# Four per-engine order lists of a fused four-layer graph kernel are replaced

## What was changed

The lists `PE_ORDER`, `DVE_ORDER`, `ACT_ORDER` and `POOL_ORDER` are replaced. The step functions, the tiles, the loads and the semaphores are the same. Two warm-up products are added (`warm:9`, `warm:10`); every other step occurs once in either version. The longest moves: on VectorE `mask_of:0` goes from the start to behind `v0:0`; `h_var:0` stands ahead of `px_low:2`; on ScalarE `r_a:1` stands ahead of `r_sq:0`, `r_sq:1` ahead of `uv_raw`, `adjTm_of:3` goes forward from near the end, `ATd_of:3` back from the middle; on GpSimd each `xb_of` stands ahead of its `sq_sum`, and `scale0:0` ahead of the squares of pair 2; on TensorE `py:0` stands ahead of `ya:1`, and `S_product:0` comes behind two more warm-up products.

```diff
 CORES = 8
 GROUP = 2
 PE_ORDER = """
-    warm:0 warm:1 warm:2 warm:3 warm:4 S_product:0 warm:5 warm:6 warm:7 D_rows:0 S_product:1 px:0 D_rows:1 warm:8
-    ha:0 px:1 hb:0 g_sum ha:1 ya:0 yb:0 S_product:2 b_sum hb:1 D_rows:2 S_product:3 ss:0 px:2 D_rows:3 qk_product
-    ha:2 wa_product hb:2 px:3 ya:1 py:0 ha:3 yb:1 ss:1 hb:3 ya:2 py:1 x1T:0 yb:2 ss:2 ya:3 x1T:1 wh:0 py:2 yb:3 ss:3
-    wh1_rows:0 wh:1 x1T:2 py:3 wh1_rows:1 hp:0 wh:2 x1T:3 wh1_rows:2 hp:1 wh:3 nx:0 wh1_rows:3 hp:2 agg:0 nx:1 hp:3
-    agg:1 nx:2 agg:2 nx:3 z:0 x3T:0 agg:3 u:0 x3T:1 z:1 x3T:2 wrows:0 z:2 u:1 u:2 wrows:1 p_sum:0 v:0 p_sum:1
-    wrows:2 x3T:3 z:3 v:1 u:3 p_sum:2 v:2 wrows:3 v:3 p_sum:3
+    warm:0 warm:1 warm:2 warm:3 warm:4 warm:5 warm:6 S_product:0 warm:7 warm:8 S_product:1 D_rows:0 px:0 warm:9
+    warm:10 D_rows:1 ha:0 px:1 hb:0 g_sum ha:1 ya:0 S_product:2 yb:0 b_sum hb:1 D_rows:2 S_product:3 ss:0 px:2
+    D_rows:3 qk_product ha:2 hb:2 px:3 wa_product py:0 ya:1 yb:1 ss:1 ha:3 hb:3 py:1 x1T:0 ya:2 yb:2 ss:2 wh:0 ya:3
+    py:2 x1T:1 yb:3 ss:3 wh1_rows:0 wh:1 x1T:2 py:3 wh1_rows:1 hp:0 wh:2 x1T:3 wh1_rows:2 hp:1 wh:3 nx:0 wh1_rows:3
+    hp:2 agg:0 nx:1 hp:3 agg:1 nx:2 agg:2 nx:3 z:0 x3T:0 agg:3 u:0 x3T:1 z:1 x3T:2 z:2 wrows:0 u:1 u:2 p_sum:0
+    wrows:1 v:0 p_sum:1 x3T:3 wrows:2 z:3 v:1 u:3 p_sum:2 v:2 wrows:3 v:3 p_sum:3
 """
 DVE_ORDER = """
-    const mask_of:0 HT_of:0 B_inv:0 HTB_dve:0 weights_of:0 HT_of:1 B_inv:1 HTB_dve:1 D_inv:0 D_inv:1 px_scaled
-    PT_first PT_of:1 W1_low g_parts px_low:1 HT_of:2 weights_of:1 B_inv:2 W2_center b_parts b2_halved HT_of:3
-    B_inv:3 D_inv:2 PT_of:2 D_inv:3 degrees px_low:2 r_high_a:1 h_var:0 PT_of:3 r_high_b:1 wa_cols y_of:0 r_low_a:1
-    r_high_b:2 r_high_a:2 px_low:3 v0:0 r_high_a:3 r_low_a:2 h_var:1 norm0:0 mask_of:1 r_low_a:3 y_of:1 r_high_b:3
-    v0:1 norm0:1 h_var:2 y_of:2 v0:2 h_var:3 e_mask:0 norm0:2 y_of:3 e_rec:0 v0:3 e_mask:1 v1_pos:0 norm0:3 e_rec:1
-    v1:0 e_mask:2 smask_cols norm1:0 v1_pos:1 e_rec:2 v1:1 e_mask:3 v1_pos:2 norm1:1 e_rec:3 v1:2 agg_b:0 v1_pos:3
-    norm1:2 v1:3 agg_b:1 v2_stat:0 norm1:3 norm2:0 agg_b:2 v2_stat:1 x3_low:0 v2_stat:2 norm2:1 agg_b:3 norm2:2 uz:0
-    x3_low:1 w_max:0 x3_low:2 v2_stat:3 uz:1 norm2:3 w_max:1 p_of:0 uz:2 v3:0 p_of:1 x3_low:3 w_max:2 norm3:0 v3:1
-    uz:3 p_of:2 norm3:1 w_max:3 v3:2 p_of:3 v3:3 norm3:2 norm3:3
+    const HT_of:0 weights_of:0 B_inv:0 HTB_dve:0 HT_of:1 B_inv:1 HTB_dve:1 D_inv:0 D_inv:1 px_scaled PT_of:1 W1_low
+    g_parts px_low:1 HT_of:2 weights_of:1 B_inv:2 W2_center b_parts b2_halved D_inv:2 HT_of:3 B_inv:3 PT_of:2
+    D_inv:3 PT_of:3 h_var:0 px_low:2 PT_first r_high_a:1 y_of:0 r_low_a:1 r_high_b:1 degrees v0:0 mask_of:0
+    r_high_b:2 px_low:3 wa_cols h_var:1 r_high_a:2 norm0:0 r_low_a:2 y_of:1 v0:1 r_high_b:3 r_high_a:3 mask_of:1
+    r_low_a:3 h_var:2 norm0:1 y_of:2 v0:2 h_var:3 e_mask:0 norm0:2 y_of:3 e_rec:0 v0:3 smask_cols e_mask:1 v1_pos:0
+    norm0:3 e_rec:1 v1:0 e_mask:2 norm1:0 v1_pos:1 e_rec:2 v1:1 e_mask:3 v1_pos:2 norm1:1 e_rec:3 v1:2 agg_b:0
+    v1_pos:3 norm1:2 v1:3 agg_b:1 v2_stat:0 norm1:3 agg_b:2 norm2:0 v2_stat:1 x3_low:0 v2_stat:2 norm2:1 agg_b:3
+    norm2:2 uz:0 x3_low:1 x3_low:2 v2_stat:3 w_max:0 uz:1 norm2:3 p_of:0 w_max:1 uz:2 v3:0 w_max:2 x3_low:3 p_of:1
+    norm3:0 v3:1 uz:3 p_of:2 norm3:1 w_max:3 v3:2 p_of:3 v3:3 norm3:2 norm3:3
 """
 ACT_ORDER = """
-    table S_of:0 S_of:1 D_row_copy W1_high r_a:0 px_high:1 r_b:0 r_sq:0 S_of:2 W2_high beta_row r_a:1 S_of:3
-    adjTm_of:0 adjTm_of:1 h_mean2:0 px_high:2 r_b:1 uv_raw r_sq:1 adjTm_of:2 r_a:2 r_b:2 px_high:3 ATd_of:0 r_sq:2
-    r_a:3 h_mean2:1 r_b:3 norm0:0 r_sq:3 ATd_of:1 x1_copy:0 norm0:1 h_mean2:2 x1_copy:1 ATd_of:2 ATd_of:3 UV_high
-    wh_cols:0 h_mean2:3 score_of:0 norm0:2 e_exp:0 wh_cols:1 x1_copy:2 wh_scaled:0 score_of:1 h_exp:0 e_exp:1
-    norm0:3 wh_cols:2 wh_scaled:1 x1_copy:3 score_of:2 h_exp:1 e_exp:2 norm1:0 wh_cols:3 wh_scaled:2 nx_copy:0
-    score_of:3 h_exp:2 e_exp:3 norm1:1 wh_scaled:3 nx_copy:1 h_exp:3 norm1:2 tanh:0 nx_copy:2 tanh:1 norm1:3 norm2:0
-    nx_copy:3 tanh:2 x3_high:0 z_of:0 norm2:1 norm2:2 x3_high:1 tanh:3 z_of:1 x3_high:2 e_col:0 z_of:2 e_col:1
-    norm2:3 adjTm_of:3 x3_high:3 z_of:3 e_col:2 norm3:0 norm3:1 e_col:3 norm3:2
+    table S_of:0 S_of:1 D_row_copy W1_high r_a:0 px_high:1 r_b:0 r_a:1 r_sq:0 S_of:2 W2_high beta_row adjTm_of:0
+    S_of:3 adjTm_of:1 h_mean2:0 r_b:1 px_high:2 r_sq:1 uv_raw r_b:2 r_a:2 px_high:3 r_sq:2 ATd_of:0 h_mean2:1
+    UV_high r_a:3 ATd_of:1 norm0:0 x1_copy:0 r_b:3 h_mean2:2 adjTm_of:2 adjTm_of:3 r_sq:3 norm0:1 x1_copy:1
+    wh_cols:0 h_mean2:3 score_of:0 norm0:2 e_exp:0 wh_cols:1 ATd_of:2 wh_scaled:0 x1_copy:2 score_of:1 h_exp:0
+    e_exp:1 norm0:3 wh_cols:2 wh_scaled:1 x1_copy:3 score_of:2 h_exp:1 e_exp:2 norm1:0 wh_cols:3 wh_scaled:2
+    nx_copy:0 score_of:3 h_exp:2 e_exp:3 norm1:1 wh_scaled:3 nx_copy:1 h_exp:3 norm1:2 tanh:0 nx_copy:2 tanh:1
+    ATd_of:3 norm1:3 norm2:0 tanh:2 nx_copy:3 x3_high:0 z_of:0 norm2:1 tanh:3 norm2:2 x3_high:1 z_of:1 x3_high:2
+    z_of:2 e_col:0 e_col:1 norm2:3 x3_high:3 z_of:3 norm3:0 e_col:2 norm3:1 e_col:3 norm3:2
 """
 POOL_ORDER = """
-    identity AT_of:0 HTB_of:2 sq_sum:0 HTB_of:3 W2_low xb_of:0 h_rstd:0 sq_sum:1 deg_rsqrt xb_of:1 r_low_b:1
-    sq_sum:2 scale0:0 h_rstd:1 r_low_b:2 AT_of:1 xb_of:2 scale0:1 r_low_b:3 h_rstd:2 sq_sum:3 xb_of:3 scale0:2
+    identity HTB_of:2 AT_of:0 sq_sum:0 HTB_of:3 W2_low xb_of:0 h_rstd:0 xb_of:1 sq_sum:1 r_low_b:1 deg_rsqrt
+    scale0:0 r_low_b:2 h_rstd:1 xb_of:2 sq_sum:2 AT_of:1 scale0:1 r_low_b:3 h_rstd:2 xb_of:3 sq_sum:3 scale0:2
     h_rstd:3 UV_low scale0:3 scale1:0 scale1:1 scale1:2 v2:0 scale1:3 scale2:0 v2:1 v2:2 scale2:1 scale2:2 v2:3
     scale2:3 scale3:0 scale3:1 scale3:2 scale3:3
 """
```

## The program it belongs to

```python
H = (adj != 0)
w = adj.reshape(N, -1)[:, :C]                      # first row
hconv = lambda x, W, b: Dn * H @ (Be * (H.T @ (x @ W.T))) + b
h = layer_norm(relu(hconv(x, W1, b1)), gamma, beta)     # layer 0, D_hidden 512
x = layernorm(x + hconv(h, W2, b2) + x)
Wh = x @ W                                         # layer 1, graph attention
att = softmax(where(adj > 0.5, leaky_relu(Wh1 + Wh2.T, 0.2), -9e15), axis=1)
x = layernorm(x + elu(att @ Wh))
x = layernorm(x + tanh(gcn_norm(adj) @ (x @ W) + b))    # layer 2
q, k = split(x @ Wqk); v = x @ Wv                  # layer 3
w = sum(q * (adj @ k), -1) / sqrt(256)
x = layernorm(x + softmax(w)[:, None] * v)
```

## Baseline

| | |
|---|---|
| time, median of 3 runs | 106.31 us (105.86 to 106.86) |
| the profiled execution's own time | 105.67 us |
| its span, slowest core (core 4) | 103.2 us (other cores 99.7 to 101.6) |
| busy TensorE / VectorE / ScalarE / GpSimd | 90.8 / 75.1 / 56.5 / 55.9 us |
| DMA, mean | 55 GB/s |
| chain that ended last, by engine | GpSimd 33%, VectorE 19%, TensorE 12%, DMA 11%, ScalarE 10%, issue 7% |

### Profiler output for the unedited kernel

How to read it: one execution, slowest core, us unless ns; L and a number is a source line. 1 busy time by engine, 2 the same in 40 slices (tenths; PEclk the granted TensorE clock), 3 DMA queues, 4 the chain that set the end, 5 groups by cost and what they waited for, 6 DMA issues and landing times.

```text
span 103.2 us, 1896 instructions; the slowest of 8 cores (99.7 to 103.2 us)
## 1 busy us (share of the span) xinstructions
PE 90.8 (88%) x582; PEld 81.2 (79%) x582; DVE 75.1 (73%) x274; ACT 56.5 (55%) x142; POOL 55.9 (54%) x104
## 2 busy tenths in 40 slices
PE   5998982999999999899999999998899999999200
PEld 4788861989999999799896869887789889999200
DVE  1584709992477667972666979899689888999970
ACT  5016156008986761844939999995574763643020
POOL 2020000725959999999999622434979254134450
PEclk9999999999999999999999999999999999999965
DMA  2889998983000000000000000000000000004214
GB/s 79 122 211 111 238 267 141 190 287 100 0 0 0 0 0 10 0 0 0 0 10 0 0 0 0 3 0 0 0 0 0 6 0 0 0 6 102 102 61 142
DMA packets 5017, 5.64 MB, mean 55 GB/s; under 512 B 1168, under 2 KB 3728, under 8 KB 5008
## 3 DMA queue, kind: packets, MB, share of 16 engines
q1 hardware_dynamic: 5008, 5.52, 22.7%
HBM read 4.47 MB, written 1.05 MB: 54 GB/s over the span
## 4 chain that ended last, share of the span: by engine, by line
POOL 33%; DVE 19%; PE 12%; DMA 11%; ACT 10%; issue 7%; SPq 3%; POOLq 1%; DVEq 0%; ACTq 0%
DMA raw_w<-in_w_t 11%; POOL rstd L1080 6%; DVE bn L725 4%; POOL r_lo L1023 4%; POOL VY L1055 4%; POOL xb L1050 4%; PE ps L473 3%; PE ps L346 3%; POOL VY L1100 2%; DVE VY L841 2%; DVE X L744 2%; POOL vare L1076 2%; POOL dinv L1044 2%; ACT VY L973 2%; PE ps L389 2%
## 5 line engine op out<-in xcount | busy, mean ns | idle before, releaser
L987 ACT ACTIVATE X<-VY,nmr,rstd 128x256 f32<-128x256 f32 x15 | 9.0, 602 | 10.9 <-POOL nmr L1083 10.9
L1076 POOL TENSOR_TENSOR vare<-mv,eps 128x2 f32<-128x2 f32 x15 | 3.6, 237 | 16.6 <-DVE mv L729 16.6
L725 DVE BATCH_NORM_STATS2 bn<-VY 128x6 f32<-128x256 f32 x32 | 12.0, 414 | 0.4 <-POOL VY L1100 0.4
L1080 POOL TENSOR_TENSOR rstd<-vare,neg_half 128x2 f32<-128x2 f32 x15 | 10.5, 701 | 0.0
L922 ACT ACTIVATE r<-ps,b_sb 128x256 f32<-128x256 f32 x16 | 6.7, 473 | 6.7 <-PE ps L352 3.4
L744 DVE TENSOR_SCALAR X<-VY,mv,rstd 128x256 f32<-128x256 f32 x17 | 6.9, 407 | 3.7 <-POOL rstd L1080 3.0
L346 PE MATMUL ps<-wuv_hi,FT_hi 128*128 128x256 f32 x32 | 9.6, 299 | 0.0
L346 PE MATMUL ps<-wuv_hi,FT_lo 128*128 128x256 f32 x32 | 9.0, 281 | 0.0
L346 PE MATMUL ps<-wuv_lo,FT_hi 128*128 128x256 f32 x32 | 9.0, 281 | 0.0
L1032 POOL TENSOR_TENSOR HTB<-HT,Binv 128x256 f32<-128x256 f32 x2 | 1.2, 614 | 14.2 <-DVE Binv L659 14.2
L882 ACT ACTIVATE S<-ps 128x256 f32<-128x256 f32 x4 | 1.5, 384 | 12.8 <-PE ps L405 12.8
(11 more groups left out here) (144 smaller groups left out, 292.9 us busy)
## 6 DMA issues: line engine op xcount, KB each, us to landing
raw_w<-in_w_t SPq DMA_DIRECT2D x2, 512.0 KB, 9.3
out_x<-X SPq DMA_DIRECT2D x3, 256.0 KB, 2.6
adj_run<-in_adj_t SPq DMA_DIRECT2D x2, 256.0 KB, 7.3
X<-in_x SPq DMA_DIRECT2D x2, 256.0 KB, 7.8
X<-in_x SPq DMA_DIRECT2D x1, 512.0 KB, 9.9
raw_qk_t<-in_wqk_t SPq DMA_DIRECT2D x1, 512.0 KB, 8.7
raw_gat_t<-in_gat_w_t SPq DMA_DIRECT2D x1, 256.0 KB, 8.4
raw_gat<-in_gat_w SPq DMA_DIRECT2D x1, 256.0 KB, 8.9
```

The lines of the kernel that those rows point to most:

```text
L725: T.bn_stats(bn6[:, layer, g, q, :], V[:, g, q, :]).then_inc(s_bn[layer], 1)
L987: A(X[:, g, q, :], V[:, g, q, :], ACT.Identity, scale=rstd[:, layer, g, q:q + 1], bias=nmr[:, layer, g, q:q + 1]).then_inc(s_xna[layer], 1)
L1076: P.tensor_tensor(vare[:, layer, g, :], mv[:, layer, g, :, 1], eps[:], ALU.add).then_inc(s_vare[layer], 1)
L1080: P.tensor_tensor(rstd[:, layer, g, :], vare[:, layer, g, :], neg_half[:, 0:G], ALU.pow).then_inc(s_rstd[layer], 1)
```

## Measured

Run time went down by 1.2%.

The changed kernel took 105.48 us (median of 21 runs, 103.94 to 107.40), the kernel before on the same chips 106.15 us (21 runs, 105.15 to 107.28). The ratio is 0.9882 with a 95% interval of 0.9844 to 0.9920. It compares only executions in which neither group of four cores is slowed at a lower granted TensorE clock and which lie within 1.5% of the fastest; the two medians hold all of them, which is why they lie closer together. In microseconds the ratio is about 1.25 us (0.0118 x 106.15).

The account below looks back on a forecast made before the run. GpSimd's nearly gapless work from about 31 to 57 us was taken as the bound; removing idle time gave 106.31 - 1.1 = 105.2 us, front and back counted zero. Predicted 105.3 us, range 104.1 to 106.7 us.

Parts of the forecast that it names:

- The two extra warm-up products and the later first S product: At the front on TensorE: they fall into slack ahead of the landing of W2 and count nothing.
- First gap: Start of GpSimd's long work: 0.97 us idle for pair 0's variance column, removed by VectorE writing it earlier.
- Second gap: Start of GpSimd's long work: 0.27 us idle for ScalarE's square of pair 1, filled by pair 1's b2 addition.
- The gaps as a sum of two: Start of GpSimd's work: closing the 0.97 us and 0.27 us gaps gives about 1.1 us in all.
- Pair 0 some 3 us earlier, pairs 1 to 3 by about 1.1 us: Pairs after GpSimd's long work: pair 0 goes on some 3 us earlier, pairs 1 to 3 gain about 1.1 us.
- Pair 3's scaling: Fourth pair's last scaling, 58.15 us, behind a 0.79 us gap: hangs on GpSimd's chain, not the last weights' low part.
- The back: Late part of the kernel: order changed less, ScalarE mostly waiting for GpSimd, counted zero.
- The strongest way to the other side: ScalarE, late: pair 3's adjacency scaling (0.69 us) and queue waits cost 1.5 us more than the front gives; 106.7 us.

## Review

### Why the prediction was right, and where its sum was only right in total

The prediction was 105.3 us, from a gain of 1.1 us (its own sum, 106.31 - 1.1, is 105.2 us); measured were 105.48 us and a ratio of 0.9882, about 1.25 us. The direction, the place and the kind of cause held: idle time taken out of GpSimd's row of work. How the parts add up did not.

**The main cause.** GpSimd has 25 us of work in a row, from the variance of the first pair to the low part of the last weights, and in the kernel before it stood idle 0.97 us at the head of it, for a small column that VectorE wrote behind two operations that were not urgent. The new VectorE list writes the column first. With that column put back in the changed kernel (and with it one product of VectorE, 0.41 us, that had stood close behind), the gap was 1.29 us, the time 1.0009 of before (0.9974 to 1.0043) and the stretch from the centering of W2 to GpSimd's last root 81.17 us, as in the kernel before; the changed kernel has 79.90 us. So the column's place is necessary. It is not sufficient: with it alone moved in the kernel before, the stretch was 81.04 us against 81.17 us, for the gap came back as 1.06 us in front of the next operation, which waits for a square by ScalarE. With the b2 addition moved into that gap as well it was 80.63 us, and with the square of pair 2 taken from behind a scaling that waits for GpSimd 80.25 us, at a time of 0.9875 of before (0.9818 to 0.9932). The gain is the opening of three gates in a row, and the three moves carry 0.92 of its 1.27 us. From W2's low part on GpSimd to the low part of the last weights they give all of it: 29.92 us before, 29.11 us in the changed kernel, 29.08 us with the three moves. The rest, 0.15 us ahead of that part and 0.24 us at the back, comes from other moves; none was tried alone.

Point by point:

- *The two extra warm-up products and the later first S product fall into slack ahead of the landing of W2, count zero.* Right. With the old front of TensorE's list in the changed kernel the time was 0.9889 of before, with the new one 0.9882, and the stretch 79.91 and 79.90 us.
- *First gap, 0.97 us.* Right: the part that holds it, from W2's low part on GpSimd to the variance of pair 0, went from 4.59 to 3.57 us. That the gain of this gap reaches the end hangs on the two gates behind it.
- *Second gap, 0.27 us, filled by the b2 addition.* The gap went, the gain did not come: this is the term that was mis-sized. From the variance of pair 0 to the low part of the last weights GpSimd took 25.33 us before and 25.54 us after, 0.21 us more instead of 0.27 us less. The rows of core 7 show what took it: the addition takes 1.50 instead of 1.27 us and the squares' sum 1.74 instead of 1.28 us, 0.69 us together, while VectorE's operations beside them grow too (last section). Others give part of that back, the degree root with 1.67 instead of 2.10 us above all: on core 7 all GpSimd durations of that part add up to 25.12 us before and 25.46 us after. The prediction held that the change does not shorten that work and only removes idle time from it or reorders it; the work itself grew by the new order.
- *The gaps as a sum of two.* The prediction added the two gaps as if each were worth its length. They are gates in a row, and behind them stood a third, of 0.57 us, for ScalarE's square of pair 2, which stood behind a scaling of the adjacency that waits for GpSimd. No row of before shows it, since GpSimd was never early enough to meet it. The new lists avoid it in two ways (on ScalarE that square stands ahead of the scaling; on GpSimd pair 0's normalisation root, `scale0:0`, comes before the squares' sum of pair 2), so the gain was not lost there. The prediction did not name this wait: that it was avoided is luck as far as the forecast goes.
- *Pair 0 some 3 us earlier, pairs 1 to 3 by about 1.1 us.* Right for pairs 0, 2 and 3, too little for pair 1. Counted from the centering of W2, the four scalings of layer 0 start 3.47, 1.70, 1.21 and 1.01 us earlier (before 21.43, 27.48, 34.27, 39.74 us; after 17.96, 25.78, 33.06, 38.73 us). Only the last one reaches the end: its 1.01 us and 0.24 us at the back make up the 1.27 us within 0.02 us.
- *Pair 3's scaling, behind a gap of 0.79 us, hangs on GpSimd's row and not on the low part of the last weights.* The gap is 0.79 us in both kernels and the part from that low part to the scaling 3.15 and 3.16 us, so it moved with the row.
- *The back, counted zero.* It gave 0.24 us (from that scaling to GpSimd's last root 41.42 to 41.18 us). Every kernel with the old late lists has 41.4 us there, also the ones with an earlier front, and every one with the new lists 41.2 us, also the one that lost the front gain. That ties it to the lists and not to the front, but the one run with the old late lists in the changed kernel gave no usable trace (its profiled execution took 189.02 us), so which move gives it stays open.
- *The strongest way to the other side: the late scaling of pair 3's adjacency blocks ScalarE and costs 1.5 us more than the front gives.* It did not happen. The scaling runs at 70.65 us on core 7 and is off ScalarE at 71.24 us, when the normalisation behind it starts; the part with it in is the one that became 0.24 us shorter.

What the sum left out, 0.15 us ahead of W2's low part and 0.24 us at the back, and what it counted in vain, 0.27 us that became +0.21 us, cancel nearly: -0.15 - 1.02 + 0.21 - 0.24 = -1.20 us by the medians, against a gain of 1.1 us forecast. That the total came so near is in part luck.

**What bounds that stage now.** Windows from 27 to 53 us on core 7 (us, then busy us and instructions of PE, PEld, DVE, ACT, POOL, granted clock, DMA share, GB/s), the kernel before and then the changed one:

```profile
27.00:53.00 26.00, 25.68 (x192) 24.18 (x190) 16.97 (x53) 15.75 (x39) 24.43 (x35) 1.00 0.01 2
```

```profile
27.00:53.00 26.00, 26.00 (x194) 24.61 (x193) 19.89 (x55) 15.17 (x40) 25.11 (x34) 1.00 0.01 2
```

TensorE is busy in all 26.00 us, and the chain of waits of the changed kernel on core 7 runs through it without a break from 27 to 53 us. The profile models where matmuls end, so this is not TensorE at its peak, and 25.68 us before, when the chain ran through GpSimd, is hardly less: it is the chain that tells the two apart. GpSimd's row shows no wait there either, so both engines are full. By this chain a further gain of GpSimd would meet TensorE; no run tried it. It also fits the two cores with a granted clock of 0.90 between 13 and 27 us: their part from W2's low part on GpSimd to the variance of pair 0 takes 4.59 and 4.88 us instead of 3.57 us. Whether the kernel before would lose as much at that clock was not tried.

### What to carry to other kernels

When an engine has a long row of work with idle time at its head, don't add the gaps up: ask for each what the next operation waits for once the engine is early, and follow it until nothing is late any more; a single move may be worth nothing and three together 1%. Look above all for a wait on another engine's list that leads back to the engine itself. And take an anchor behind the last landing before comparing two traces: whole spans moved by 3 us with a landing, the stretches behind it agreed within 0.3 us in the kernel before. Look at every core all the same: a late load, a lost race between two engines and, as far as the traces tell, a lower granted clock each set single cores apart here, by 0.7 to 1.3 us.

### What the runs showed of the hardware

GpSimd and VectorE slow each other, to a degree that reordering alone can change. VectorE on core 7 of the kernel before:

```profile
20.80 0.29 DVE L624 TENSOR_SCALAR b_half<-b_row 128x256 f32<-128x256 f32 x1
...
27.68 0.42 DVE L714 CAST r_hi<-r 128x512 fp32r<-128x512 f32 x1
```

and of the changed kernel:

```profile
19.98 1.36 DVE L624 TENSOR_SCALAR b_half<-b_row 128x256 f32<-128x256 f32 x1
...
28.66 0.99 DVE L718 TENSOR_TENSOR r_lo<-r,r_hi 128x512 fp32r<-128x512 f32 x1
29.58 1.50 DVE L714 CAST r_hi<-r 128x512 fp32r<-128x512 f32 x1
```

and GpSimd beside the first of them:

```profile
19.80 1.39 POOL L1055 TENSOR_TENSOR VY<-VY 128x512 f32<-128x512 f32 x1 [1.76 <-ACT VY L937]
```

The halving of b2 takes 0.29 us in the kernel before, where GpSimd is idle, and 1.36 us here, ending at 21.34 us, 0.15 us after GpSimd's sum ends at 21.19 us. The cast takes 0.42 us before and 1.50 us here, beside the squares' sum from 29.06 to 30.80 us; and that sum, begun while VectorE's subtraction of 0.99 us was running, takes 1.74 instead of 1.28 us. One waits for the other to end; they don't share. The Trainium skill, page "SBUF — State Buffer", section "Who interferes with whom", says so: a VectorE instruction in a two-port mode, or with two inputs in SBUF, and a GpSimd instruction that reads SBUF exclude each other for the whole instruction, and the later one blocks. By that rule, the trace agrees: the delays here are 1.07 and 1.08 us, nearly the 1.21 and 1.22 us for which the GpSimd operation still ran, and not a fraction of a shared rate. It is why the durations of one order don't hold in another, and part of why the gap of 0.27 us that the b2 addition filled gave nothing.

The rows of one core point to the same wait where nothing was reordered between cores. In the changed kernel VectorE normalises one graph for layer 3's first product just as GpSimd starts two additions. On core 7, and then on core 2 with GpSimd's row behind it:

```profile
72.17 0.41 DVE L744 TENSOR_SCALAR X<-VY,mv,rstd 128x256 f32<-128x256 f32 x1
```

```profile
72.84 1.51 DVE L744 TENSOR_SCALAR X<-VY,mv,rstd 128x256 f32<-128x256 f32 x1
72.93 2.61 POOL L1100 TENSOR_TENSOR VY<-VY,X 128x512 f32<-128x512 f32 x2
```

GpSimd's additions start 0.09 or 0.10 us behind VectorE's operation on all eight cores. On seven of them VectorE takes 0.40 or 0.41 us; on core 2 it takes 1.10 us longer, nearly one of the two additions of 1.3 us. The granted clock is 1.00 there, TensorE waits 1.20 us for the result, and the back of core 2, from pair 3's scaling in layer 0 to GpSimd's last root, takes 42.31 us instead of 41.2 us. It is the slowest core of that execution. The starts that the trace records do not tell which engine goes first; whether the timed executions scatter for this reason was not tried.
